# A new order of work within each step of an attention stage, with its first normalisation a batch ahead

## The chip, the cores and the metric

The kernel runs on one core of a Trainium2 chip. The core has five engines that each take their instructions in order: TensorE (PE; its weight loads are listed apart as PEld), VectorE (DVE), ScalarE (ACT), GpSimd (POOL) and SyncE (SP), which here only issues DMAs. They wait for one another by semaphores. The metric is the device time of one execution in microseconds. Before the change three runs took 587.1, 587.2 and 587.76 us; the median is 587.2.

## The reference

A gated cross-attention followed by a gated mixture of experts, each with a residual. Cut to what matters:

```python
def layernorm(x): return (x - mean(x)) / sqrt(var(x) + 1e-5)

# x, ctx: 16 batches of 128 rows of 256; 8 heads of 32
def attention(q, kv, mask):
    qp, kp, vp = q @ Wq + bq, kv @ Wk + bk, kv @ Wv + bv
    w = einsum('bidh,bodh->bioh', qp, kp) / sqrt(32)
    w = softmax(where(mask == 0, -1e10, w), axis=keys)
    return einsum('bioh,bodh->bidh', w, vp) @ Wo + bo

def experts(x):                                  # 8 experts, the best 2 of each row
    bids = sigmoid(x @ conf_w.T + conf_b) * wealth
    best, which = top_k(bids, 2)
    combine = one_hot(which) weighted by softmax(best)
    return sum over e of combine[e] * ((silu(x @ gate[e].T) * (x @ up[e].T)) @ down[e].T)

x = x + tanh(g_xattn) * attention(layernorm(x), ctx, mask)
x = x + tanh(g_ffn) * experts(layernorm(x))
```

## The kernel before

The program has two stages with a barrier between them. The attention stage (`phase_a`) handles the 16 batches of 128 rows one after another: 128 rows lie on the 128 partitions. It ends with each row written, by indirect DMA, into a table in device memory sorted by expert. The expert stage (`phase_b`) walks that table in blocks of 128 rows and is the same before and after.

The attention stage is software-pipelined by hand. Each engine has a function `step(k)` that is called for k = 0 to 19 and lists what that engine does in step k: the scores of batch k, the rest of the attention of batch k-1, the second normalisation and the expert confidences of batch k-2. In every even step from 4 on a pair of batches is routed (`choose`, called `front`: nine small VectorE pieces), and in every odd step from 5 on the slots of that pair are weighed (`weigh_up`, called `back`: eight pieces). The order of work on an engine is the order of the lines in its `step`; nothing else moves instructions.

One batch goes through these operations. The names are those of the functions; several engines have a function of the same name, which is that engine's part.

- `norm_1` (VectorE) scales x by its statistics into `xn`. The statistics come from `stats_1`, `moments_1`, `variances_1` (VectorE) and the power -1/2 from `rstd_1` (GpSimd, for a pair of batches). TensorE transposes `xn` into a bank, `norm_1_turned` (ScalarE) copies it out, and `queries` (TensorE) multiplies it by Wq. `keys` and `values` (TensorE) use the context, which is loaded already transposed.
- `queries_keys` (VectorE) adds the biases and scales; `masks` (TensorE) puts the additive mask into the four score banks and `scores` adds the products of queries and keys.
- `tops` (VectorE) takes the row maxima, `exponents` (ScalarE) does eight exponentials with sums.
- `weights_turned` (TensorE) transposes the weights in two halves, copied out by `turned_0` and `turned_1` (ScalarE). The first half's bank also takes the transposed `xn` of the next batch, the second half's bank the transposed rows of the second normalisation, so each of these transpositions waits for such a copy.
- `sums` and `sums_wide` (VectorE) invert the row sums and spread them over 256 columns (`rinv_w`); TensorE transposes them (`sums_turned`) and ScalarE copies them out. `attended` (TensorE, then VectorE) multiplies weights and values and scales the result; `attention_out` multiplies by Wo.
- `residual` (VectorE) adds x; `stats_2`, `moments_2`, `variance_2` (VectorE), `rstd_2` (GpSimd) and `norm_2` (VectorE) make the second normalisation, the tile `rows`. TensorE transposes it, `norm_2_turned` (ScalarE) copies it, `confidence` multiplies it by the confidence weights.
- `slots` (TensorE, then VectorE) counts the rows per expert; `scatter` (GpSimd) issues four indirect DMAs for a pair.

Beside this, in steps 4, 6, 8 and 10 ScalarE rounds a piece of the first expert's weights (`round_piece`, L112) ahead of `turned_0`, and GpSimd then subtracts it from the original (`split_piece`, L116). In even steps GpSimd also makes the additive mask of the next pair (`additive_mask`). In step 0 VectorE builds the bias rows and clears a weight buffer (`biases`).

Of the kernel before, what the change touches and what calls it, by code (L numbers as in the profile page):

```python
# [123 lines left out]
def phase_a(nc, a_ctx, g):  # L124
# [118 lines left out]
    def _(sp):  # L243
# [23 lines left out]
        load_x(3)  # L267
        sp.wait_ge(const_pool, 2)
# [32 lines left out]
    def _(pool):  # L301
# [85 lines left out]
    def _(act):  # L387
# [53 lines left out]
        def step(k):  # L441
            if is_row(k - 2):
                norm_2_turned(k - 2)
            if is_row(k):
                values(k)
                norm_1_turned(k)
            if is_row(k - 1):
                turned_1(k - 1)
                sums_turned(k - 1)
# [11 lines left out]
            if is_row(k):  # L461
                turned_0(k)

        for k in STEPS:
            step(k)

    @block.tensor
    def _(pe):
# [87 lines left out]
        def confidence(b):  # L556
            pe.wait_ge(x2t_ok, b + 1)
            pe.wait_ge(t1_ok, min(b + 2, B))
# [5 lines left out]
        def step(k):  # L564
            if k == 0:
                pe.wait_ge(keys_ld, 16)
            if is_row(k):
                keys(k)
                if k == 0:
                    pe.wait_ge(const_ld, 16 * N_CONST)  # L570
                    for kk in range(KD):
                        ins = pe.matmul(ps_y, b_cols[:, 2 * KD + kk:2 * KD + kk + 1].to_broadcast([P, P]),
                                        wo_s[:, kk, :], start=(kk == 0), stop=(kk == KD - 1))
                    ins.then_inc(bias_ps, 1)
                values(k)
            if is_row(k - 1):
                pe.wait_ge(exp_ok, 2 * k - 1)
                after(pe, rt_ok, k - 1)
                weights_turned(k - 1, 0, ps_t0, t0_ps)
            if is_row(k - 2):  # L580
                pe.wait_ge(xn2_ok, k - 1)
                after(pe, ez_ok, k - 2)
                turned(ps_x2t, rows[:, (k - 2) // 2 % ROWS_RING, k % 2, 0, :], x2t_ps)
            if back_pair(k) is not None:
                slots(back_pair(k))
            if is_row(k):
# [5 lines left out]
                turned(ps_xt, xn[:, k % 2, :], xt_ps)  # L592
            if is_row(k - 1):
                pe.wait_ge(exp_ok, 2 * k)
                after(pe, x2t_ok, k - 1)
                weights_turned(k - 1, 1, ps_t1, t1_ps)
            if is_row(k):
                queries(k)
            if is_row(k - 1):
                sums_turned(k - 1)  # L600
                attended(k - 1)
            if is_row(k):
                scores(k)
            if is_row(k - 2):
                confidence(k - 2)
            if is_row(k - 1):
                attention_out(k - 1)

        for k in STEPS:
# [5 lines left out]
    def _(dve):  # L615
# [170 lines left out]
        variances_1(0)  # L786
        dve.wait_ge(const_ld, 16 * N_CONST)
# [21 lines left out]
        def step(k):  # L809
            front = choose(front_pair(k)) if front_pair(k) is not None else 9 * (lambda: None,)  # L810
            back = weigh_up(back_pair(k)) if back_pair(k) is not None else 8 * (lambda: None,)
            if is_row(k - 2):
                norm_2(k - 2)
            back[1]()
            front[0]()
            if is_row(k):
                norm_1(k)
            back[0]()
            front[1]()
            back[2]()  # L820
            if is_row(k - 1):
                sums(k - 1)
            front[2]()
            back[3]()
            if is_row(k - 1):
# [475 lines left out]
```

## Time and profile before

| | |
|---|---|
| median of three runs | 587.2 us (587.1 to 587.76) |
| the profiled execution | 586.08 us, span 584.3 us, mean granted clock 0.954 |
| TensorE, its weight loads | busy 509.2 us (87%), 418.8 us (72%) |
| VectorE, ScalarE, GpSimd | busy 295.6 us (51%), 250.9 us (43%), 203.6 us (35%) |
| chain of waits | TensorE 60% of the span, all of it in the expert stage |

The span runs from the first to the last instruction of the core; the time of the run has 1.8 us around it. Shares are of the whole span, so they mix the attention stage (up to about 190 us) with the expert stage. A bracket at the end of a timeline row gives how long the engine stood idle before the instruction, and what ended the wait. Matmul ends are modelled.

### The profile page before, as it was taken

How to read it: one execution, taken by the hardware profiler on the slowest of the kernel's cores; microseconds unless marked ns; L12 is line 12 of the kernel's file. 1: busy time of each engine (PE TensorE's matmuls, PEld its weight loads, DVE VectorE, ACT ScalarE, POOL GpSimd, SP SyncE). 2: the span in 40 equal slices, each digit the busy share in tenths (PEclk: the TensorE clock that was granted, in tenths of full speed). 3: DMA queues.
4: the chain of work that ended last, by engine and by line, in shares of the span. 5: the costliest groups of instructions: out<-in, count | busy, mean ns of one | idle time of the engine just before them, and what ended most of it. 6: DMA issues, size and time to landing. Idle time of an engine off the chain costs nothing.

```text
span 584.3 us, 12035 instructions
## 1 busy us (share of the span) xinstructions
PE 509.2 (87%) x3223; PEld 418.8 (72%) x3224; DVE 295.6 (51%) x714; ACT 250.9 (43%) x660; POOL 203.6 (35%) x232
## 2 busy tenths in 40 slices
PE   4498898989950699989999999998999999999992
PEld 3377676767730477868888888887788888888871
DVE  1655877777742587683333333338533333333331
ACT  1346657576530576662323333327533333233230
POOL 3002355453335187392121221216832222121212
PEclk9789999999965699999999999999999999999996
DMA  8604122211112797771111211154311111111111
GB/s 294 237 29 137 48 90 94 71 38 47 47 55 82 213 313 249 234 243 27 27 27 27 27 27 27 27 174 114 99 27 28 27 27 27 27 27 27 29 25 18
DMA packets 26459, 49.86 MB, mean 85 GB/s; under 512 B 3264, under 2 KB 22848, under 8 KB 24384
## 3 DMA queue, kind: packets, MB, share of 16 engines
q1 hardware_dynamic: 17840, 32.57, 16.9%
q0 software_dynamic: 7296, 9.47, 9.6%
q10 hardware_dynamic: 1296, 7.48, 4.0%
q8 instruction: 13, 0.21, 0.2%
q14 instruction: 14, 0.11, 0.1%
HBM read 36.76 MB, written 12.75 MB: 85 GB/s over the span
## 4 chain that ended last, share of the span: by engine, by line
PE 60%; issue 2%; DVE 1%; DMA 1%; ACT 1%; POOL 0%; DVEq 0%; SPq 0%; POOLq 0%; ACTq 0%
PE ps_g L1018 19%; PE ps_u L1018 18%; PE ps_y L1034 11%; PE ps_t L1024 5%; PE ps_y L1033 5%; PE ps_x L1008 1%; PE ps_y L1036 1%; DVE meta L1164 1%; DMA out<-y_out,ids 1%; DVE x_lo L1166 1%; ACT x_hi L1092 1%; DMA xb<-expert_rows 0%; POOL out L1220 0%; POOL y_out L1236 0%; DVEq L1084 0%
## 5 line engine op out<-in xcount | busy, mean ns | idle before, releaser
L1171 DVE TENSOR_TENSOR act_s<-silu,ps_u 128x512 f32<-128x512 f32 x76 | 52.2, 687 | 176.5 <-ACT silu L1096 176.5
L1096 ACT ACTIVATE silu<-ps_g 128x512 f32<-128x512 f32 x76 | 45.4, 598 | 190.5 <-PE ps_u L1018 190.5
L1034 PE MATMUL ps_y<-w_dn,a_hi 128*128 (+1 forms) x312 | 117.3, 404 | 1.0 <-DVE y_ring L1182 1.0
L1235 POOL CAST ids<-meta 128x1 int32 x39 | 10.2, 261 | 200.6 <-DVE y_ring L1182 198.2
L1033 PE MATMUL ps_y<-w_dn,a_lo 128*128 (+1 forms) x273 | 79.6, 292 | 0.0
L1220 POOL DMA_INDIRECT out<-y_out,ids x40 | 64.6, 1615 | 30.7 <-POOL y_out L1236 30.4
L1018 PE MATMUL ps_g<-w_hi,x_hi 128*128 128x512 f32 x152 | 62.3, 410 | 8.0 <-DVE x_lo L1166 8.0
L1034 PEld LDWEIGHTS ps_y<-w_dn,a_hi 128*128 128x128 f32 x312 | 58.8, 189 | 9.7 <-DVE y_ring L1182 1.2
L1018 PE MATMUL ps_g<-w_hi,x_lo 128*128 128x512 f32 x152 | 60.9, 401 | 0.0
L1018 PE MATMUL ps_u<-w_hi,x_hi 128*128 128x512 f32 x152 | 60.7, 399 | 0.0
L1018 PE MATMUL ps_g<-w_lo,x_hi 128*128 128x512 f32 x152 | 60.5, 398 | 0.0
L1018 PE MATMUL ps_u<-w_lo,x_hi 128*128 128x512 f32 x152 | 60.3, 397 | 0.0
L1018 PE MATMUL ps_u<-w_hi,x_lo 128*128 128x512 f32 x152 | 60.0, 395 | 0.0
L1033 PEld LDWEIGHTS ps_y<-w_dn,a_lo 128*128 128x128 f32 x273 | 51.4, 188 | 1.8
L1175 DVE TENSOR_TENSOR a_lo<-ps_t,a_hi 128x512 fp32r<-128x512 f32 x77 | 52.5, 681 | 0.1
L406 ACT ACTIVATE pr<-ps_s,ntop 128x128 f32<-128x128 f32 x128 | 45.1, 378 | 14.8 <-DVE ntop L644 14.8
L116 POOL TENSOR_TENSOR w_dn<-raw,w_dn 128x1024 fp32r<-128x1024 f32 x16 | 42.8, 2682 | 22.4 <-ACT w_dn L112 22.4
L1100 ACT ACTIVATE a_hi<-ps_t 128x512 fp32r<-128x512 f32 x77 | 46.2, 600 | 0.0
L1024 PE MATMUL ps_t<-ident,act_s 128*128 128x128 f32 x308 | 46.1, 272 | 0.0
L338 POOL TENSOR_TENSOR rstd<-mv,minus_half 128x1 f32<-128x1 f32 x16 | 9.0, 563 | 93.3 <-DVE mv L681 93.3
L1024 PEld LDWEIGHTS ps_t<-ident,act_s 128*128 128x128 f32 x308 | 37.3, 141 | 5.2
L1018 PEld LDWEIGHTS ps_g<-w_hi,x_hi 128*128 128x128 f32 x152 | 28.9, 190 | 16.6 <-DVE x_lo L1166 10.7
(156 smaller groups left out, 943.7 us busy)
## 6 DMA issues: line engine op xcount, KB each, us to landing
raw<-in_w_experts SPq DMA_DIRECT2D x8, 2048.0 KB, 8.7
raw<-in_w_experts ACTq DMA_DIRECT2D x7, 1024.0 KB, 5.3
xb<-expert_rows SPq DMA_DIRECT2D x39, 129.0 KB, 2.1
x_all<-in_x SPq DMA_DIRECT2D x16, 128.0 KB, 2.2
ctx_s<-in_ctx_t SPq DMA_DIRECT2D x16, 128.0 KB, 2.1
out<-x SPq DMA_DIRECT2D x16, 128.0 KB, 1.7
expert_rows<-pad_rows SPq DMA_DIRECT2D x8, 129.0 KB, 2.7
mask_s<-in_mask SPq DMA_DIRECT2D x8, 128.0 KB, 2.3
```

The lines of the kernel that those rows point to most:

```text
L116: eng.tensor_tensor(lo, src, hi.bitcast(F32), ALU.subtract).then_inc(done, 1)
L406: ins = act.activation(pr[:, b % 2, h, :], ps_s[:, j, m * S:(m + 1) * S], ACT.Exp, bias=ntop[:, b % 2, h:h + 1], accum_out=rsum[:, b % 2, ...
L1018: ins = pe.matmul(bank[:, :], x_part[:, kk, :], w_part[:, at:at + CH], start=(i == 0), stop=(i == len(passes) - 1))
L1024: ins = pe.transpose(ps_t[c][:, n * P:(n + 1) * P], act_s[c][:, n * P:(n + 1) * P], ident[:, :])
L1033: pe.matmul(ps_y2[:, 0:DM], a_lo[c][:, n, :], w[:, 0:DM], start=False, stop=False)
L1034: ins = pe.matmul(ps_y2[:, :], a_hi[c][:, n, :], w, start=(k == 0), stop=(k == KI - 1))
L1096: act.activation(silu[c][:, :], ps_g[c][:, :], ACT.Silu).then_inc(silu_ok, 1)
L1100: act.activation(a_hi[c][:, :, :].rearrange("p k s -> p (k s)"), ps_t[c][:, :], ACT.Copy).then_inc(a_hi_ok, 1)
L1171: dve.tensor_tensor(act_s[c][:, :], silu[c][:, :], ps_u[c][:, :], ALU.mult).then_inc(act_ok, 1)
L1175: dve.tensor_tensor(a_lo[c][:, :, :].rearrange("p k s -> p (k s)"), ps_t[c][:, :], a_hi[c][:, :, :].rearrange("p k s -> p (k s)").bitcast( ...
L1220: pool.indirect_dma_start(out[:, :], bass.IndirectOffsetOnAxis(ap=ids[:, 0:1].bitcast(U32), axis=0), y_out[:, :], None, compute_op=ALU.add ...
L1235: pool.tensor_copy(ids[:, :], meta[:, bass.ds(at(), 1), 1:2].rearrange("p a b -> p (a b)")).then_inc(ids_ok, 1)
```

## The change

On VectorE, `norm_1` moves from batch k in step k to batch k+1, with its statistics and the load of x one batch earlier too, and `rstd_1` and `variances_1` from odd to even steps. `norm_2` moves from the head of the step to behind the widened sums, and the scaling in `attended` from before `tops` to behind it. The pieces of `back` and `front` keep their order among themselves. On TensorE the step begins with the masks and the transposition of `xn`; the transposition of `rows` goes behind `queries`, `attended` behind `scores`, `keys` and `values` are those of batch k+1, and the first half of batch k's weights is turned at the end of step k. On ScalarE `norm_1_turned` comes first and `values` of batch k+1 last. `sums_wide` is a maximum of two equal inputs in place of a copy.

```diff
@@ SyncE: one more x ahead
+        load_x(4)
...
-            if is_row(k + 4):
-                load_x(k + 4)
+            if is_row(k + 5):
+                load_x(k + 5)
@@ GpSimd step
-            if k % 2 == 1 and is_row(k + 1):
-                rstd_1((k + 1) // 2)
+            if k % 2 == 0 and is_row(k + 2):
+                rstd_1((k + 2) // 2)
@@ ScalarE step
-            if is_row(k - 2):
-                norm_2_turned(k - 2)
             if is_row(k):
-                values(k)
                 norm_1_turned(k)
             if is_row(k - 1):
                 turned_1(k - 1)
+            if is_row(k - 2):
+                norm_2_turned(k - 2)
+            if is_row(k - 1):
                 sums_turned(k - 1)
...
                 turned_0(k)
+            if is_row(k + 1):
+                values(k + 1)
@@ TensorE step: one line for its order
+                pe.wait_ge(t1_ok, min(k, B))
...
@@ VectorE, widening
-            dve.tensor_copy(rinv_w[:, :].rearrange("p (m j d) -> p m j d", m=KD, j=4),
-                            rinv[:, :].rearrange("p (j m) -> p m j", m=KD).unsqueeze(3).to_broadcast([P, KD, 4, D]))               .then_inc(rinv_ok, 1)
+            wide = rinv[:, :].rearrange("p (j m) -> p m j", m=KD).unsqueeze(3).to_broadcast([P, KD, 4, D])
+            dve.tensor_tensor(rinv_w[:, :].rearrange("p (m j d) -> p m j d", m=KD, j=4), wide, wide, ALU.max)\
+               .then_inc(rinv_ok, 1)
@@ VectorE prologue
+        norm_1(0)
+        stats_1(2)
+        moments_1(2)
@@ VectorE step
-            if is_row(k):
-                norm_1(k)
...
+            if is_row(k):
+                tops(k)
             if is_row(k - 1):
                 attended(k - 1)
...
+            if is_row(k + 1):
+                norm_1(k + 1)
...
-            if k % 2 == 1 and is_row(k + 1):
-                variances_1((k + 1) // 2)
+            if k % 2 == 0 and is_row(k + 2):
+                variances_1((k + 2) // 2)
```

TensorE before, from `scores(4)` to the masks of step 5. L510 is `scores`, L559 and L561 `confidence`, L544 and L546 `attention_out`, L481 `keys`, L486 `values`, L517 a half of the turned weights, L473 a transposition, L552 and L553 `slots`, L502 the masks:

```order
61 L510 MATMUL ps_s<-qk_t 128x128 x8
62 L559 MATMUL bank<-bias,ones 128x8
63 L561 MATMUL bank<-w_rest_s,xn_t 128x8 x2
64 L544 MATMUL bank<-bias,ones 128x256
65 L546 MATMUL bank<-w_rest_s,att_t 128x256 x2
66 L481 MATMUL bank<-ctx_s,w_keys_s 128x128 x4
67 L486 MATMUL bank<-w_rest_s,ctx_s 128x256 x2
68 L517 MATMUL bank<-ident,pr 128x128 x4
69 L473 MATMUL bank<-ident,rows 128x128 x2
70 L552 MATMUL bank<-oh_b,ltri 128x16
71 L553 MATMUL bank<-run,ones 128x16
72 L502 MATMUL ps_s<-mask_b,ident_b 128x256 x4
```

TensorE now, from `scores(4)` to the transposition of `xn` in step 5; the line numbers are those of the changed file (`scores` L514, `attended` L540, `confidence` L562 and L564, `keys` L485, `attention_out` L548 and L550, `values` L490, turned weights L521, masks L506, transposition L477):

```order
60 L514 MATMUL ps_s<-qk_t 128x128 x8
61 L540 MATMUL bank<-pr_t,v_s 32x128 x8
62 L562 MATMUL bank<-bias,ones 128x8
63 L564 MATMUL bank<-w_rest_s,xn_t 128x8 x2
64 L485 MATMUL bank<-ctx_s,w_keys_s 128x128 x4
65 L548 MATMUL bank<-bias,ones 128x256
66 L550 MATMUL bank<-w_rest_s,att_t 128x256 x2
67 L490 MATMUL bank<-w_rest_s,ctx_s 128x256 x2
68 L521 MATMUL bank<-ident,pr 128x128 x4
69 L506 MATMUL ps_s<-mask_b,ident_b 128x256 x4
70 L477 MATMUL bank<-ident,xn 128x128 x2
71 L556 MATMUL bank<-oh_b,ltri 128x16
```

The transposition of `rows` is gone from between the turned weights and the masks (it stands behind `queries` now), `attended` has come behind `scores`, `keys` ahead of `attention_out`, and `slots` behind the transposition of `xn`.

VectorE before, at the head of step 5, up to its `queries_keys` (L639). L688 is `norm_2`, L751 the sum of weights (`back`), L633 `norm_1`, L746 `slots`, L755 positions, L649 `sums`, L759 a piece of `back`, L654 `sums_wide`:

```order
88 L688 TENSOR_SCALAR rows<-x,mv,rstd 128x2x256
89 L751 TENSOR_SCALAR wsum<-ratio 128x2
90 L633 TENSOR_SCALAR xn<-x_all,mv,rstd 128x256
91 L746 TENSOR_TENSOR at_e<-oh,bank 128x32
92 L755 TENSOR_REDUCE pos_f<-at_e 128x4
93 L649 RECIPROCAL rinv<-rsum 128x8
94 L759 RECIPROCAL wrec<-wsum 128x2
95 L654 COPY rinv_w<-rinv 128x256
96 L639 SCALAR_TENSOR_TENSOR qk_t<-bank,bqk_c 128x512
```

VectorE now at the same place:

```order
92 L758 TENSOR_SCALAR wsum<-ratio 128x2
93 L655 RECIPROCAL rinv<-rsum 128x8
94 L753 TENSOR_TENSOR at_e<-oh,bank 128x32
95 L661 TENSOR_TENSOR rinv_w<-rinv 128x256
96 L762 TENSOR_REDUCE pos_f<-at_e 128x4
97 L695 TENSOR_SCALAR rows<-x,mv,rstd 128x2x256
98 L766 RECIPROCAL wrec<-wsum 128x2
99 L645 SCALAR_TENSOR_TENSOR qk_t<-bank,bqk_c 128x512
```

`norm_2` and the widening now stand behind `slots` (the write of `at_e`), which waits for TensorE; `norm_1` is no longer here.

GpSimd before, from `rstd_2` (L338) of step 4 to the end of step 5. L325 is the additive mask, L344 the row numbers, L116 the weight split, L334 `rstd_1`, L355 the scatter:

```order
33 L338 TENSOR_TENSOR rstd<-mv,minus_half 128x1
34 L325 TENSOR_SCALAR mask_b<-mask_s 128x256
35 L344 COPY rows<-token 128x4
36 L116 TENSOR_TENSOR w_lo<-raw,w_hi 128x1024
37 L338 TENSOR_TENSOR rstd<-mv,minus_half 128x1
38 L334 TENSOR_TENSOR rstd<-mv,minus_half 128x2
39 L355 DMA expert_rows<-rows,pos 17408x258 x4
```

GpSimd now, the same two steps (the `rstd_2` of step 3 is in the first row's x2):

```order
31 L339 TENSOR_TENSOR rstd<-mv,minus_half 128x1 x2
32 L335 TENSOR_TENSOR rstd<-mv,minus_half 128x2
33 L326 TENSOR_SCALAR mask_b<-mask_s 128x256
34 L345 COPY rows<-token 128x4
35 L116 TENSOR_TENSOR w_lo<-raw,w_hi 128x1024
36 L339 TENSOR_TENSOR rstd<-mv,minus_half 128x1
37 L356 DMA expert_rows<-rows,pos 17408x258 x4
```

`rstd_1` has moved from the odd step, ahead of the scatter, into the even step, ahead of the mask and the split.

## Rows read from the trace of the kernel before

**Rows 1.** Timeline, step 7: start, duration, engine, line, operation, tiles, count, [idle before].

```profile
86.16 0.73 PE L510 MATMUL ps_s<-qk_t 32*128 32x128 f32 x16
...
90.97 0.64 ACT L413 ACTIVATE pr_t<-bank 128x512 f32<-128x512 f32 x1
...
91.58 0.44 PE L473 MATMUL bank<-ident,rows 128*128 128x128 f32 x2 [0.96 <-DVE rows L688]
...
92.30 0.38 PE L473 MATMUL bank<-ident,xn 128*128 128x128 f32 x2
```

**Rows 2.** Timeline, step 8, in which a weight piece is rounded.

```profile
94.46 0.64 PE L536 MATMUL bank<-pr_t,v_s 128*32 128x128 f32 x16
...
95.09 0.73 PE L510 MATMUL ps_s<-qk_t 32*128 32x128 f32 x16
95.24 0.42 DVE L660 TENSOR_TENSOR att_t<-bank,rinv_t 128x256 f32<-128x256 f32 x1
...
95.90 1.23 DVE L644 TENSOR_REDUCE ntop<-ps_s 128x8 f32<-128x1024 f32 x1
...
96.24 0.27 PE L544 MATMUL bank<-bias,ones 128*128 128x256 bf16 x1
...
98.97 0.60 PE L517 MATMUL bank<-ident,pr 128*128 128x128 f32 x4
99.11 0.56 POOL L338 TENSOR_TENSOR rstd<-mv,minus_half 128x1 f32<-128x1 f32 x1 [2.42 <-DVE mv L681]
...
99.76 1.09 POOL L325 TENSOR_SCALAR mask_b<-mask_s 128x256 bf16<-128x256 int32 x1
...
100.95 0.64 ACT L413 ACTIVATE pr_t<-bank 128x512 f32<-128x512 f32 x1
...
101.19 2.35 POOL L116 TENSOR_TENSOR w_lo<-raw,w_hi 128x1024 fp32r<-128x1024 f32 x1
...
101.57 2.12 DVE L654 COPY rinv_w<-rinv 128x256 f32<-128x256 f32 x1
...
101.73 0.41 PE L473 MATMUL bank<-ident,xn 128*128 128x128 f32 x2 [0.31 <-ACT pr_t L413]
...
103.81 0.69 DVE L639 SCALAR_TENSOR_TENSOR qk_t<-bank,bqk_c 128x512 f32<-128x512 f32 x1
```

**Rows 3.** Timeline of VectorE: `tops` of batch 9 and of batch 15.

```profile
105.48 1.23 DVE L644 TENSOR_REDUCE ntop<-ps_s 128x8 f32<-128x1024 f32 x1
...
159.45 1.23 DVE L644 TENSOR_REDUCE ntop<-ps_s 128x8 f32<-128x1024 f32 x1
```

**Rows 4.** Timeline of VectorE in steps 0 to 2: the cleared buffer, then two `tops`.

```profile
22.92 3.47 DVE L806 MEMSET w_dn<- 128x4096 f32 x1 [0.80 <-issue]
...
32.95 1.22 DVE L644 TENSOR_REDUCE ntop<-ps_s 128x8 f32<-128x1024 f32 x1 [0.45 <-PE ps_s L510]
...
41.37 1.23 DVE L644 TENSOR_REDUCE ntop<-ps_s 128x8 f32<-128x1024 f32 x1 [0.22 <-PE ps_s L510]
```

**Rows 5.** The instructions of L654, the widening: shortest, median, longest in ns.

```profile
L654 DVE COPY rinv_w<-rinv x16: 285/545/2154, 27.3 to 164.3; 128x256 f32<-128x256 f32 x16
```

**Rows 6.** Line 116 in the expert stage: VectorE's durations, then timeline of both engines.

```profile
L116 DVE TENSOR_TENSOR w_lo<-raw,w_hi x28: 1210/1218/2117, 197.6 to 412.1; 128x1024 fp32r<-128x1024 f32 x28
...
246.66 5.76 POOL L116 TENSOR_TENSOR w_dn<-raw,w_dn 128x1024 fp32r<-128x1024 f32 x2 [2.01 <-ACT w_dn L112]
...
251.74 2.90 DVE L116 TENSOR_TENSOR w_lo<-raw,w_hi 128x1024 fp32r<-128x1024 f32 x2 [0.34 <-ACT w_hi L112]
```

**Rows 7.** Busy time by stretch: engines, then granted clock, DMA share, GB/s.

```profile
22.00:27.20 5.20, 0.00 (x0) 0.00 (x0) 4.36 (x6) 0.03 (x1) 0.00 (x0) 0.52 0.87 353
```

**Rows 8.** Timeline of the tail: `residual(15)`, `slots(6)`, the first of the last scatters.

```profile
170.29 0.48 DVE L667 SCALAR_TENSOR_TENSOR x<-bank,tanh_g,x_all 128x256 f32<-128x256 f32 x1 [1.90 <-PE bank L546]
...
173.71 0.19 DVE L746 TENSOR_TENSOR at_e<-oh,bank 128x32 f32<-128x32 f32 x1 [0.75 <-PE bank L553]
...
175.66 1.04 POOL L355 DMA_INDIRECT expert_rows<-rows,pos  x1 [3.37 <-DVEq L778]
```

More of the change, by code:

```diff
@@ L462, in step @@
                 turned_0(k)
+            if is_row(k + 1):
+                values(k + 1)
+        values(0)
         for k in STEPS:
@@ L564, in step @@
         def step(k):
-            if k == 0:
-                pe.wait_ge(keys_ld, 16)
-            if is_row(k):
[L568 to L585, printed above, removed]
             if is_row(k):
@@ L592, in step @@
                 turned(ps_xt, xn[:, k % 2, :], xt_ps)
+            if back_pair(k) is not None:
+                slots(back_pair(k))
             if is_row(k - 1):
                 pe.wait_ge(exp_ok, 2 * k)
-                after(pe, x2t_ok, k - 1)
+                after(pe, ez_ok, k - 2)
                 weights_turned(k - 1, 1, ps_t1, t1_ps)
@@ L598, in step @@
                 queries(k)
+            if is_row(k - 2):
+                pe.wait_ge(xn2_ok, k - 1)
+                pe.wait_ge(t1_ok, min(k, B))
+                after(pe, ez_ok, k - 2)
+                turned(ps_x2t, rows[:, (k - 2) // 2 % ROWS_RING, k % 2, 0, :], x2t_ps)
             if is_row(k - 1):
                 sums_turned(k - 1)
-                attended(k - 1)
             if is_row(k):
                 scores(k)
+            if is_row(k - 1):
+                attended(k - 1)
             if is_row(k - 2):
                 confidence(k - 2)
+            if is_row(k + 1):
+                keys(k + 1)
             if is_row(k - 1):
                 attention_out(k - 1)
+            if is_row(k + 1):
+                values(k + 1)
+            if is_row(k):
+                pe.wait_ge(exp_ok, 2 * k + 1)
+                after(pe, rt_ok, k)
+                weights_turned(k, 0, ps_t0, t0_ps)
+        pe.wait_ge(keys_ld, 16)
+        keys(0)
+        pe.wait_ge(const_ld, 16 * N_CONST)
+        for kk in range(KD):
+            ins = pe.matmul(ps_y, b_cols[:, 2 * KD + kk:2 * KD + kk + 1].to_broadcast([P, P]),
+                            wo_s[:, kk, :], start=(kk == 0), stop=(kk == KD - 1))
+        ins.then_inc(bias_ps, 1)
+        values(0)
         for k in STEPS:
@@ L811, in step @@
             back = weigh_up(back_pair(k)) if back_pair(k) is not None else 8 * (lambda: None,)
+            back[1]()
+            front[0]()
+            if is_row(k - 1):
+                sums(k - 1)
+            back[0]()
+            front[1]()
+            if is_row(k - 1):
+                sums_wide(k - 1)
+            back[2]()
+            front[2]()
             if is_row(k - 2):
                 norm_2(k - 2)
-            back[1]()
-            front[0]()
-            if is_row(k):
-                norm_1(k)
[L818 to L823, printed above, removed]
             back[3]()
-            if is_row(k - 1):
-                sums_wide(k - 1)
             if is_row(k):
@@ L832, in step @@
             back[4]()
+            if is_row(k):
+                tops(k)
             if is_row(k - 1):
@@ L836, in step @@
             back[5]()
-            if is_row(k):
-                tops(k)
+            if is_row(k + 1):
+                norm_1(k + 1)
             front[5]()
@@ L851, in step @@
                 stats_2(k - 1)
-            if is_row(k + 2):
-                stats_1(k + 2)
+            if is_row(k + 3):
+                stats_1(k + 3)
             front[8]()
@@ L856, in step @@
                 moments_2(k - 1)
-            if is_row(k + 2):
-                moments_1(k + 2)
+            if is_row(k + 3):
+                moments_1(k + 3)
             if is_row(k - 1):
                 variance_2(k - 1)
-            if k % 2 == 1 and is_row(k + 1):
-                variances_1((k + 1) // 2)
+            if k % 2 == 0 and is_row(k + 2):
+                variances_1((k + 2) // 2)
         for k in STEPS:
```

1 line of the change is left out of this document (removed).

## The prediction

> **What bounds the kernel now.** I read the shares of the page first, then the chain of waits, then the timeline. The table above shows TensorE busy for 87% of the span and the expert stage, from about 190 us on, filled by its matmuls. The change does not touch that stage, so all it can do is let the expert stage start earlier. The chain of waits cannot be followed back into the attention stage (it ends at the barrier between the stages), so the stage is read from the timeline, one step at a time. I measure a step from one `scores` to the next.
>
> A plain step is in [rows 1]: `scores(7)` at 86.16, `turned_0` on ScalarE at 90.97 (4.81 later), then TensorE stands still for 0.96 us until VectorE has written `rows` (that is `norm_2`), and only then come the masks and the transposition of `xn`, at 92.30. The next `scores` starts at 95.09: 8.93 us. ScalarE had been able to release `xn` at about 91.6; it was TensorE's own queue, with `norm_2`'s transposition in front, that held it. In a step that also rounds a weight piece (k = 4, 6, 8, 10; [rows 2] is k = 8) `turned_0` starts only 5.86 after `scores`, and the `xn` transposition follows 0.78 behind it. There the wait for `norm_2` is hidden by the rounding. From the `tops` of batch 8 to that of batch 9 it is 9.58 us; from batch 2 to batch 15 it is 118.08 us for 13 steps [rows 2 to 4], so the four rounding steps take 38.3 and the other nine 79.8, or 8.86 each.
>
> **The change in a plain step.** `norm_2`'s transposition goes behind `queries`, so the 0.96 us stall leaves the path. What is late next? TensorE now does, between `scores` and the first half of the turned weights (`t0`), `attended`, `confidence`, `keys`, `attention_out` and `values`. From the rows: `scores` and `confidence` 1.15 (95.09 to 96.24), `attended` at most 0.64 (I take 0.55, since its matmuls overlap the next ones), `attention_out`, `keys` and `values` 2.73 (96.24 to 98.97), `t0` itself 0.60 [rows 2]. That is 5.03, so `turned_0` starts at about 5.05 where it started at 4.81 [rows 1]: part of the gain goes to a TensorE that is now full up to there. From there the order is as in [rows 2]: 0.78 to the `xn` transposition, and from that to the next `scores` 2.79 (92.30 to 95.09, [rows 1]), with `values` and `norm_2`'s copy now off that path. Sum 5.05 + 0.78 + 2.79 = 8.62. Bounds: 8.38 if `turned_0` still starts at 4.81; 8.93 if something else takes the place of the stall. Nine steps at 8.62 instead of 8.86: 2.2 us gained.
>
> `attended` on VectorE moves behind `tops`; it then starts about 0.81 + 1.2 after `scores` and takes 0.42 [rows 2], done at 2.4, while TensorE reaches `attention_out` only at about 2.6 (1.15 + 0.55 + `keys`, a third of 2.73). Its cover is `keys`; without it the cost would be some 0.9. `norm_1`, now a batch ahead, fills VectorE time between `attended` and `residual`, which waits for TensorE; the earlier load of x on SP's queue adds one issue in the prologue, ahead of loads needed 10 us later. Both cost nothing there.
>
> **The change in a rounding step.** ScalarE's sequence exponents, rounding, `turned_0` stays, so 5.86 + 0.78 + 2.79 = 9.43 would be the step; `slots` now stands between the `xn` transposition and the second half of the turned weights, ahead of `queries`, for which I add 0.1 to 0.2. I take 9.65: four times 9.65 against 38.3 loses 0.3.
>
> Here lies the risk. VectorE's `slots`, which waits for TensorE, now stands ahead of the widening, of `norm_2` and of `queries_keys`. TensorE reaches it at 5.86 + 0.78 + about 0.6 = 7.2, so the widening runs near 7.35 and `norm_2` between 7.8 and 8.3; `queries_keys` is due at 5.86 + 0.78 + 2.08 = 8.72 (101.73 to 103.81). On GpSimd the step now holds five things: `rstd_2`, which starts 2.87 behind `attention_out` (96.24 to 99.11), at 5.5; `rstd_1`, moved here from the odd step, about 0.7 more; the mask at 6.9, 1.09 long; and the weight split 1.43 behind the mask's start, at 8.3, 2.35 long. So VectorE's `norm_2` gets in 0 to 0.5 us before the split. I take it that it does.
>
> **The widening.** As a copy it took 0.285 at best and 2.15 at worst [rows 5]. The long ones are those that met the split: 101.57 + 2.12 ends 0.15 behind GpSimd's 101.19 + 2.35 [rows 2]. Yet `queries_keys` followed at once at 103.81 and `queries` was only just done, so the hold cost little. As a maximum of two equal inputs it takes about 0.42 (`attended`, of the same 128x256, [rows 2]): 0.13 dearer alone. That two inputs in SBUF do not free it from GpSimd is shown in the expert stage: a subtraction of two SBUF tiles takes 1.22 us on VectorE in the median, but two of them took 2.90 from 251.74 on, because GpSimd's pair, begun at 246.66, ran until 252.42 [rows 6]. I count nothing for the widening: in a plain step it is ready over 1 us before TensorE's transposition of it comes up.
> The Trainium skill's "SBUF — State Buffer" ("Who interferes with whom") states the same as a rule, that a VectorE instruction with two SBUF inputs contends with a GpSimd instruction that reads SBUF; if the maximum needed no shared port, a rounding step could come down by the 0.15 between 9.58 and 9.43, 0.6 in all, and by this rule by nothing. Rows 6 agree with the rule.
>
> **Start and tail.** In step 0 VectorE builds the biases and clears a buffer (22.92 + 3.47, [rows 4]); TensorE idles over it and its clock falls to the lower level, 1.2 of 2.4 GHz (granted 0.52 in the mean from 22.0 to 27.2, [rows 7]). Before, `norm_1(1)`, its transposition and `queries(1)` came behind that. Now they run ahead of it (VectorE 0.3 later through `norm_1`), and behind it stand one statistics pair, the reciprocals, the widening and `queries_keys(1)`, which I put at 22.92 + 3.47 + 0.3 + 1.2 = 27.9. `tops` follows 1.67 later (103.81 to 105.48) plus some 0.4 for the low clock, at 30.0 instead of 32.95. But the clock is still low for the matmuls packed behind `scores(1)`; I put that step at 9.3 instead of 8.42 (32.95 to 41.37), so 2.0 us remain. Bounds 1 and 3.2.
>
> In the tail the last scatters run one behind another on GpSimd, from 175.66, 5.37 behind `residual(15)` at 170.29 [rows 8]. Before, VectorE's `slots(6)` waited 0.75 for TensorE, with `norm_2(15)`'s transposition in front; now `slots` goes first and only the short weighing stands behind `norm_2(15)`. I take 1.0 off the 5.37, and leave `residual(15)` where it was after its `scores` (between 0.5 later and 0.5 earlier: `norm_2(14)`'s transposition is now ahead of the turned sums).
>
> **Sum.** Start -2.0, nine plain steps -2.2, four rounding steps +0.3, tail -1.0: -4.9 us. The profiled execution took 586.08 (span 584.3), 1.1 under the median of 587.2; the difference is carried over to the median: 582.3 us.
>
> **Rivals.**
> *The split comes first (slower).* If `norm_2` reaches the port after GpSimd has begun the split, it is held to the split's end as the copy was: 8.3 + 2.35 + 0.15 = 10.8, then `queries_keys` at 10.9 and `scores` 0.7 later, 11.65 instead of 9.65. Four times 2.0 is 8.0: 590.3 us, slower than before. It decides where `norm_2` starts after 8.3; two of the four would give 586.3. For it speaks how thin the margin is; against it, that the mask and the small copy ahead of the split must themselves wait for whatever VectorE has begun.
> The same page of the Trainium skill says that a VectorE `tensor_scalar` can enter the two-port mode and that the later of the two blocks fully; `norm_2` is one.
> *Nothing measurable.* The plain steps stay at 8.86 (TensorE's packed run, or scatters that hold `norm_2`, replace the stall), the start keeps 1.0 and the tail is even: -1.0, or about 586.2.
> *More than forecast.* `t0` is never last: nine steps at 8.38 (-4.4), start -3.2, tail -1.5, rounding steps as before: -9.1, 578.1.
>
> **Chances.** Forecast (579 to 585.5) 0.55; more than forecast 0.08; nothing measurable 0.14; split first 0.17; a low clock in steps where TensorE now waits 1.1 us for `turned_0`, or something I did not see, 0.06. A change under 0.2% (1.2 us) cannot be told from none. So faster 0.63, same 0.14, slower 0.23. The range that holds 8 in 10 runs from 577.5 to 590; the forecast's own is 579 to 585.5.
>
> **What would show it.** In the profile after: plain steps of about 8.6 with `turned_0` some 5.05 after `scores` and no TensorE wait for `rows`; `tops(1)` near 30; in the rounding steps `norm_2` under 0.8 us and done before the split starts. A `norm_2` of over 2 us there, ending with the split, is the first rival; plain steps still near 8.9 are the second. Wrong altogether would be a TensorE wait that names `keys`' load or `attended`.

## The result, and the profile after

| | before | after |
|---|---|---|
| median, lowest, highest | 587.15 (586.2 to 587.76) us | 581.62 (580.4 to 582.64) us |
| ratio of the two, 95% interval | | 0.9909 (0.9882 to 0.9935) |
| profiled execution, span | 586.08, 584.3 us | 580.4, 578.5 us |
| mean granted clock | 0.954 | 0.965 |
| TensorE, VectorE, GpSimd busy | 87%, 51%, 35% | 88%, 50%, 35% |
| end of the attention stage (the first clearing of `y_out`) | 190.68 | 184.93 |
| from there to the end of the span | 393.62 | 393.57 |

The change made the kernel 5.5 us faster; 582.3 was forecast. All of it comes from the attention stage, as the last two rows show. I divide that stage into three stretches, cut at `scores(2)` and `scores(15)`: the start 40.57 to 38.91 (-1.66), the thirteen steps 118.09 to 116.58 (-1.51), the tail 32.02 to 29.44 (-2.58). They were forecast at -2.0, -1.9 and -1.0.

A plain step after, batch 13, from the timeline of TensorE and ScalarE (start, duration, engine, line, operation, [idle before]); L514 is `scores`, L485 `keys`, L521 `t0`, L414 `turned_0`, L477 a transposition:

```profile
138.03 0.73 PE L514 MATMUL ps_s<-qk_t 32*128 32x128 f32 x16 [0.35 <-DVE qk_t L645]
...
139.75 1.14 PE L485 MATMUL bank<-ctx_s,w_keys_s 128*128 128x128 f32 x8
...
142.56 0.60 PE L521 MATMUL bank<-ident,pr 128*128 128x128 f32 x4
...
143.20 0.60 ACT L414 ACTIVATE pr_t<-bank 128x512 f32<-128x512 f32 x1 [0.21 <-PE bank L521]
...
143.94 0.41 PE L477 MATMUL bank<-ident,xn 128*128 128x128 f32 x2 [0.29 <-ACT pr_t L414]
...
146.76 0.73 PE L514 MATMUL ps_s<-qk_t 32*128 32x128 f32 x16 [0.35 <-DVE qk_t L645]
```

The stall of 0.96 for `rows` in [rows 1] is gone. But `turned_0` has moved from 4.81 to 5.17 behind `scores`, and it is now TensorE's `t0` that it waits for. The step is 8.73. What TensorE waited for in these thirteen steps, first before, then after (waiting tile and line, releaser: us in all, times, longest):

```profile
PE bank L473 <- DVE rows L688: 11.4, 13, 1.0
PE bank L473 <- ACT pr_t L413: 1.2, 4, 0.3
```

```profile
PE bank L477 <- ACT pr_t L414: 5.5, 9, 1.0
PE ps_s L514 <- DVE qk_t L645: 4.5, 13, 0.3
PE ps_s L506 <- ACT pr L407: 0.6, 4, 0.2
```

So 12.6 us of waiting became 10.6, about 2 less. TensorE's busy time grew by 0.3 (105.4 to 105.7), and the gaps too short for this list by as much, which leaves the 1.5 gained. The removed wait of 11.4 came back as a wait for the turned weights (four of 1.0 in the rounding steps, five of 0.3) and as 0.35 in every step for `qk_t`, which `attended` used to fill on TensorE.

A rounding step after (k = 8) and the top of the next, all engines; L326 is the mask, L661 the widening, L695 `norm_2`, L116 the split, L769 a running count of `back`, L650 `tops`:

```profile
92.81 0.73 PE L514 MATMUL ps_s<-qk_t 32*128 32x128 f32 x16 [0.35 <-DVE qk_t L645]
...
98.66 0.63 ACT L414 ACTIVATE pr_t<-bank 128x512 f32<-128x512 f32 x1
...
99.71 1.09 POOL L326 TENSOR_SCALAR mask_b<-mask_s 128x256 bf16<-128x256 int32 x1
100.03 0.42 DVE L661 TENSOR_TENSOR rinv_w<-rinv 128x256 f32<-128x256 f32 x1
100.46 0.63 DVE L695 TENSOR_SCALAR rows<-x,mv,rstd 128x512 f32<-128x512 f32 x1
...
101.10 2.35 POOL L116 TENSOR_TENSOR w_lo<-raw,w_hi 128x1024 fp32r<-128x1024 f32 x1
102.12 1.36 DVE L769 TENSOR_TENSOR run<-run,oh_b 128x8 bf16<-128x8 bf16 x1
102.26 0.73 PE L514 MATMUL ps_s<-qk_t 32*128 32x128 f32 x16 [0.35 <-DVE qk_t L645]
...
103.40 1.21 DVE L650 TENSOR_REDUCE ntop<-ps_s 128x8 f32<-128x1024 f32 x1
```

`norm_2` is done before the split starts, in all four such steps: it starts 0.59 to 0.66 ahead of the split and ends 0.01 or 0.02 ahead of it. The widening, held for 2.12 in [rows 2], runs at 0.42 inside the mask. What meets the split now is a count of 128x8 elements: it ends 0.03 behind the split, takes 1.36 where it takes 0.15 alone, and pushes `tops` to 1.14 behind `scores` where 0.80 is usual. In this kernel that costs under 0.1 a step, because `t0` is late anyway.

Start and tail after, the answers to [rows 4], [rows 7] and [rows 8]: cleared buffer, TensorE's transposed sums, two `scores`; then two stretches (engines, granted clock, DMA share, GB/s); then `attention_out(15)`, `residual(15)`, the first of the last scatters.

```profile
23.20 3.47 DVE L816 MEMSET w_dn<- 128x4096 f32 x1 [0.80 <-issue]
...
28.00 0.69 PE L528 MATMUL bank<-ident,rinv_w 128*128 128x128 f32 x2 [4.10 <-DVE rinv_w L661]
28.62 1.24 PE L514 MATMUL ps_s<-qk_t 32*128 32x128 f32 x16
...
38.91 0.73 PE L514 MATMUL ps_s<-qk_t 32*128 32x128 f32 x16 [0.35 <-DVE qk_t L645]
...
27.20:33.00 5.80, 5.00 (x44) 3.97 (x45) 3.17 (x7) 2.20 (x12) 2.28 (x3) 0.50 0.39 105
155.00:166.00 11.00, 7.42 (x83) 5.06 (x82) 7.17 (x32) 5.80 (x25) 4.32 (x5) 1.00 0.13 47
...
163.83 1.03 PE L550 MATMUL bank<-w_rest_s,att_t 128*128 128x256 f32 x4
...
164.90 0.48 DVE L674 SCALAR_TENSOR_TENSOR x<-bank,tanh_g,x_all 128x256 f32<-128x256 f32 x1 [0.74 <-PE bank L550]
...
169.13 1.04 POOL L356 DMA_INDIRECT expert_rows<-rows,pos  x1 [2.13 <-DVEq L785]
```

`tops(1)` came at 29.93 (30.0 was forecast), but TensorE came out of a wait of 4.10 and the clock was at its lower level, 1.2 GHz, until about 33; the step behind it took 10.29 by `scores`. In the tail the clock stays at 2.4 GHz up to 166.

### The profile page after: what moved, and what is told of

Read it like the earlier page. It is cut to its first block, busy times and chain, and to the rows that moved or that the text cites. A ratio compares the mean times of both kernels' runs of the same rounds, so it can differ in the third digit from the quotient of the medians.

```text
span 578.5 us, 12019 instructions
## 1 busy us (share of the span) xinstructions
PE 508.3 (88%) x3223; PEld 418.1 (72%) x3224; DVE 287.3 (50%) x714; ACT 250.5 (43%) x660; POOL 204.7 (35%) x232
## 3 DMA queue, kind: packets, MB, share of 16 engines
q1 hardware_dynamic: 17840, 32.57, 17.1%
## 4 chain that ended last, share of the span: by engine, by line
PE 61%; issue 2%; DVE 1%; DMA 1%; ACT 1%; POOL 0%; DVEq 0%; SPq 0%; POOLq 0%; ACTq 0%
PE ps_g L1028 19%; PE ps_u L1028 18%; PE ps_y L1044 11%; PE ps_t L1034 5%; PE ps_y L1043 5%; PE ps_x L1018 1%; PE ps_y L1046 1%; DVE meta L1174 1%; DMA out<-y_out,ids 1%; DVE x_lo L1176 1%; ACT x_hi L1102 1%; DMA xb<-expert_rows 0%; POOL out L1230 0%; POOL y_out L1246 0%; DVEq L1094 0%
## 5 line engine op out<-in xcount | busy, mean ns | idle before, releaser
L116 POOL TENSOR_TENSOR w_dn<-raw,w_dn 128x1024 fp32r<-128x1024 f32 x16 | 42.8, 2685 | 22.1 <-ACT w_dn L112 22.1
L1028 PEld LDWEIGHTS ps_g<-w_hi,x_hi 128*128 128x128 f32 x152 | 28.9, 190 | 16.4 <-DVE x_lo L1176 10.6
L116 DVE TENSOR_TENSOR w_lo<-raw,w_hi 128x1024 fp32r<-128x1024 f32 x28 | 34.6, 1276 | 6.9 <-ACT w_hi L112 6.8
```

Source lines behind the costliest of these rows:

```text
L116: eng.tensor_tensor(lo, src, hi.bitcast(F32), ALU.subtract).then_inc(done, 1)
L1028: ins = pe.matmul(bank[:, :], x_part[:, kk, :], w_part[:, at:at + CH], start=(i == 0), stop=(i == len(passes) - 1))
```

## The experiments

Each kernel ran beside the kernel before on the same chip. The table gives, from each trace, the start of `scores(2)` and `scores(15)`, the length of plain and rounding steps and of the steps behind a rounding (from one `scores` to the next), and the end of the stage; then the time against the kernel before. The step behind the first rounding is left out of its column where it is as short as a plain one.

| kernel | scores(2) | plain | rounding | behind it | scores(15) | stage end | us against before, ratio |
|---|---|---|---|---|---|---|---|
| before | 40.57 | 8.61-8.96 | 9.59 | 8.93 | 158.66 | 190.68 | |
| after | 38.91 | 8.73 | 9.45 | 8.79 | 155.49 | 184.93 | -5.5, 0.9909 (0.9882-0.9935) |
| copy_back | 38.71 | 8.73 | 9.46 | 9.03 | 156.01 | 185.30 | -5.2, 0.9913 (0.9892-0.9934) |
| max_only | 39.91 | 8.60-8.96 | 9.71 | 8.94 | 158.49 | 191.39 | +1.2, 1.0023 (1.0013-1.0033) |
| turn_rows_first | 39.94 | 10.01-10.29 | 10.30 | 10.20 | 172.63 | 206.57 | +16.0, 1.0281 (1.0262-1.0301) |
| norm_1_late | 40.20 | 8.73-8.87 | 9.45 | 8.79 | 156.96 | 185.99 | -3.0, 0.9947 (0.9926-0.9968) |
| start_old_order | 39.29 | 8.73 | 9.45 | 8.79 | 155.89 | 184.89 | -6.5, 0.9891 (0.9873-0.9910) |
| tail_old_order | 38.85 | 8.73 | 9.46 | 8.78 | 155.44 | 188.09 | -3.5, 0.9947 (0.9928-0.9965) |
| split_early | 38.73 | 8.74 | 10.68 | 8.73 | 160.03 | 189.17 | -0.7, 0.9985 (0.9962-1.0008) |
| t0_first | 38.73 | 8.41-8.51 | 9.46 | 8.74 | 153.72 | 182.84 | -7.0, 0.9876 (0.9855-0.9896) |
| memset_pool | 33.04 | 8.73 | 9.46 | 8.79 | 149.63 | 179.01 | -11.6, 0.9797 (0.9780-0.9813) |
| round_early | 38.63 | 8.73 | 8.73 | 9.42 | 154.86 | 183.77 | -5.6, 0.9905 (0.9887-0.9923) |
| three_edits | 33.15 | 8.41-8.51 | 8.50 | 8.41 | 143.02 | 171.84 | -17.1, 0.9709 (0.9685-0.9734) |
| four_edits | 35.48 | 8.42-8.51 | 8.51, then 9.43-9.57 | 8.42 | 148.39 | 177.49 | -12.2, 0.9784 (0.9768-0.9801) |

### The widening

```diff
-  dve.tensor_tensor(rinv_w, wide, wide, ALU.max)     # after
+  dve.tensor_copy(rinv_w, wide)                      # copy_back
```

> The changed kernel with the widening of the reciprocals as a copy again; all else as changed. In the changed kernel's trace the maximum of step 9 runs from 100.03 for 0.42 us while GpSimd's mask runs from 99.71 to 100.80, norm_2 starts at 100.46 and GpSimd's split at 101.10. Theory A (as forecast: the form of the widening is worth nothing): 581 to 582 us, step 8 to 9 still 9.45 from scores to scores. Theory B (the maximum is what lets norm_2 in before the split): the copy is held to the mask's end at about 100.8, done near 101.0, norm_2 comes behind the split's start and is held to its end; each of the four rounding steps grows by about 2.0 us, together 8: about 589.5 us, with a norm_2 of over 2 us that ends with the split.

By the time the two are not told apart. The trace of the kernel with the copy does show a difference; mask and widening of its step 8:

```profile
99.76 1.40 POOL L326 TENSOR_SCALAR mask_b<-mask_s 128x256 bf16<-128x256 int32 x1
...
100.07 0.29 DVE L660 COPY rinv_w<-rinv 128x256 f32<-128x256 f32 x1
```

The copy is cheaper than the maximum (0.29 against 0.42), but in three of the four rounding steps the mask beside it takes 1.40 instead of 1.09 (in step 4 it keeps 1.08 beside the same copy). In those three the split starts 0.3 later, the count is held longer, and the next step takes 9.03 instead of 8.79: 0.24 in three steps, under 1 us.

The other way round, the kernel before with only the maximum (max_only):

> The kernel before with one edit: the reciprocal sums are widened by the maximum of the view with itself, the order of work is untouched. In the four rounding steps the widening there stands inside GpSimd's split of 2.35 us. Theory A (an operation with two inputs in the on-chip buffer is held to the end of the split, as the small running update of the changed kernel was at 1.37 us for 0.15): the maximum takes about 2.1 us in these four steps too, they stay at 9.58 us from scores to scores, 586 to 588 us. Theory B (the maximum runs beside GpSimd's work at 0.42 us, as it did beside the mask in the changed kernel): the four steps fall to about 8.9 us, 4 x -0.7 = -2.8, about 584 us.

```profile
82.11 2.35 POOL L116 TENSOR_TENSOR w_lo<-raw,w_hi 128x1024 fp32r<-128x1024 f32 x1
...
82.51 2.23 DVE L655 TENSOR_TENSOR rinv_w<-rinv 128x256 f32<-128x256 f32 x1
```

The maximum is held to the end of the split as the copy was (84.74 against 84.46), the rounding steps take 9.71, and the kernel is 0.2% slower than before. So the widening was worth nothing where it stood; what freed it was its place ahead of the split, and there the maximum is slightly the better form by the traces.

### The transposition of `rows`

turn_rows_first puts `norm_2` and its transposition back to the head of the step, on three engines, with TensorE's `slots` ahead of it, and leaves the rest of the new order.

```diff
 TensorE
+  turned(ps_x2t, rows...)      # ahead of masks(k)
   masks(k)
...
   queries(k)
-  turned(ps_x2t, rows...)
```

> The changed kernel with the transposition of rows back at the head of TensorE's step (slots ahead of it, since VectorE's slots stand ahead of the masks' step), its copy first on ScalarE and norm_2 first on VectorE, as before; attended, keys and t0 stay where the change put them. Theory A (that transposition is what the plain step gained from; attended behind tops is only affordable because of it): residual now comes 3.87 us after scores, so norm_2 ends near 6.7, the transposition of xn starts near 7.4 instead of 5.92, plain steps take about 10.2 instead of 8.75 and rounding steps about 10.2 instead of 9.45: about +16 us, 597 us, slower than the kernel before. Theory B (the stall was never on the path): plain steps stay at 8.75 to 8.9, 581.5 to 583.

```profile
66.50 0.55 DVE L696 TENSOR_SCALAR rows<-x,mv,rstd 128x512 f32<-128x512 f32 x1 [0.58 <-POOL rstd L339]
...
67.10 0.44 PE L477 MATMUL bank<-ident,rows 128*128 128x128 f32 x2 [1.29 <-DVE rows L696]
```

Plain steps grew by about 1.47 and rounding steps by 0.85, 16.1 us in thirteen steps, as theory A had it. The kernel is slower than before, and slower than theory A's 597 us, as the start lost 1.0 more and the tail 4.5 (33.94 against 29.44). With `scores` at 60.35, `norm_2` starts at +6.15; in the kernel before `norm_2` started at +4.82 (90.98; the wait that it ends is in [rows 1]). The other moves, `attended` behind `tops` and `attention_out` behind `keys`, make `norm_2` 1.3 us later, as `residual` comes 3.87 behind `scores` where it came 2.60. They are affordable only because its transposition moved behind `queries`. So the order is one piece, and its parts cannot be priced one by one.

### The normalisation a batch ahead

```diff
-  norm_1(k + 1)      # middle of step k
+  norm_1(k)          # head of step k, from k = 1
```

> The changed kernel with one part undone: from step 1 on the first normalisation of batch k is issued at the head of VectorE's step k instead of in the middle of step k-1; loads, statistics and everything else stay ahead as they are. Theory A (the part is worth nothing by itself between batches: in a plain step the transpose of xn starts 5.9 us behind the scores, held by turned_0, and VectorE has 1.15 us to spare between the second normalisation and TensorE's use of it): steps stay at 8.74 and 9.45, the start behaves as with the old order there, 580.5 to 582 us. Theory B (the 0.40 us of it stand ahead of the widening and the second normalisation on the path): 0.3 to 0.4 a step in thirteen steps, about 586 us.

The steps keep their lengths, but for one of 8.80 and one of 8.87, which is theory A; the start loses 1.29 (`scores(2)` at 40.20). The time lost lies between the 1.06 at the stage end and the 2.5 that the two differences from before give, which is more than theory A allowed; the six runs lie from 581.2 to 584.2 us, so its size stays open.

start_old_order delays `norm_1(1)` alone, behind the biases and the clearing.

> The changed kernel, with norm_1(1) behind the biases and the cleared buffer in step 0, as before. Theory A (the start gained because queries(1) ran ahead of the cleared buffer; the low clock that follows then ate part of it): scores(1) near 31.3 instead of 28.62 and scores(2) near 40.5 instead of 38.91, so +1.6 us: 583.2 us. Theory B (the start gained nothing by itself): scores(2) stays near 38.9, 581.6 us.

Theory A fell, and theory B was near. `scores(1)` came 1.83 later (30.45), but `scores(2)` only 0.38, and the time is not worse at all. (In four traces that share the changed kernel's start `scores(2)` lies between 38.63 and 38.91.)

```profile
26.41 0.69 PE L477 MATMUL bank<-ident,xn 128*128 128x128 f32 x2 [4.66 <-DVE xn L639]
...
30.45 1.10 PE L514 MATMUL ps_s<-qk_t 32*128 32x128 f32 x16 [0.36 <-DVE qk_t L645]
...
32.05 1.16 PE L485 MATMUL bank<-ctx_s,w_keys_s 128*128 128x128 f32 x8
```

TensorE wakes at 26.41 instead of 28.00 and does the transposition and `queries(1)` at the lower clock; by `keys` (1.16; in the changed kernel 2.08) the clock is back. In the changed kernel that early work is done before the wait, and what runs at 1.2 GHz instead is `scores`, `attended` and `keys`, all on the path.

### The clearing

```diff
-  dve.memset(w_dn...)       # VectorE, step 0
+  pool.memset(w_dn...)      # GpSimd, ahead of step 0
```

> The changed kernel with one edit: the clearing of the expert buffer (3.47 us on VectorE at 23.20, on which the widening of batch 0 and so TensorE wait) is issued on GpSimd, which is idle from 13.8 to 27.5 us. Theory A (it stands on the path of the start, and the fall of the granted clock to 0.50 from 27.2 to 33.0 us follows from the wait of TensorE that it makes): scores(1) at about 24.6 instead of 28.62 (-4.0), the step behind it 8.8 instead of 10.29 (-1.5): about 576 us. Theory B (the clock falls all the same, or another wait takes its place): scores(2) at best 4 earlier, 577.5 to 581.6 us.

```profile
13.71 3.51 POOL L367 MEMSET w_dn<- 128x4096 f32 x1
...
24.59 0.73 PE L515 MATMUL ps_s<-qk_t 32*128 32x128 f32 x16 [0.47 <-DVE qk_t L646]
...
27.20:33.00 5.80, 5.29 (x35) 4.05 (x33) 3.34 (x11) 4.62 (x20) 0.58 (x1) 1.00 0.94 345
```

Theory A, and 1 us more: `scores(1)` at 24.59, the clock granted in full, the next step 8.45. At `scores(2)` the clearing had cost 5.9 us, 1.84 of them in the step that ran at the lower clock (10.29).

### The tail

tail_old_order keeps the old order in the last attention step (k = 16) alone.

> The changed kernel, with only step 16 in the old order: TensorE turns rows of batch 14 ahead of the second half of the weights of batch 15, ScalarE copies in that order, VectorE does norm_2(14) first. Theory A (residual(15) came 2.2 us earlier because the old order made TensorE wait twice, which cost 0.6 us by itself and then the clock, which fell before attended(15)): residual(15) goes back to about 11.6 us behind scores(15), with matmuls of attention_out at the low clock (1.9 instead of 1.03 us for four), about +2.2 us: 583.8 us. Theory B (the 2.2 us come from the order alone, by waits): residual(15) about 10 us behind scores(15) with the clock still granted, +0.6: 582.2 us.

```profile
161.66 0.44 PE L479 MATMUL bank<-ident,rows 128*128 128x128 f32 x2 [1.95 <-DVE rows L706]
...
162.67 1.09 PE L523 MATMUL bank<-ident,pr 128*128 128x128 f32 x4 [0.56 <-ACT xn_t L429]
...
166.56 1.91 PE L552 MATMUL bank<-w_rest_s,att_t 128*128 128x256 f32 x4
...
168.52 0.48 DVE L685 SCALAR_TENSOR_TENSOR x<-bank,tanh_g,x_all 128x256 f32<-128x256 f32 x1 [1.89 <-PE bank L552]
155.00:166.00 11.00, 7.22 (x75) 5.08 (x74) 5.52 (x21) 5.38 (x23) 4.38 (x5) 0.84 0.14 49
```

Theory A by the time (583.61 us), and the stage ends 3.16 later. The row to see is the wait of 1.95 for `rows`: in step 16 no `xn` comes behind it. The second half of the turned weights starts at 162.67 (160.50 in the changed kernel), the clock falls, and `attention_out(15)` takes 1.91 instead of 1.03. `residual(15)` is 13.08 behind `scores(15)`, against 9.41; theory A had 11.6. In the kernel before, where the granted clock was 0.69 from 163 to 170, `attention_out(15)` took as long:

```profile
168.34 1.91 PE L546 MATMUL bank<-w_rest_s,att_t 128*128 128x256 f32 x4
```

### The split

```diff
-  additive_mask(); tokens(); scatter(); split_piece()
+  split_piece(); additive_mask(); tokens(); scatter()
```

> The changed kernel with one edit: in the four rounding steps GpSimd's split is issued ahead of the mask, so that it runs from about 3.4 us to 5.75 us before the end of the step, when VectorE comes to the widening and the second normalisation. Theory A (these two are held to the end of the split): the widening or norm_2 ends about 1.2 us later, VectorE reaches qk_t that much later, the four steps go from 9.45 to about 10.6 us, +4.8 us in all: about 586.4 us, the gain of the change nearly gone. Theory B (nothing is held; or what is held is not on the path): 581.6 us, within 0.6.

```profile
101.78 2.34 POOL L116 TENSOR_TENSOR w_lo<-raw,w_hi 128x1024 fp32r<-128x1024 f32 x1
...
102.21 2.19 DVE L661 TENSOR_TENSOR rinv_w<-rinv 128x256 f32<-128x256 f32 x1
```

Theory A: 1.2 us in each of four steps, and the gain of the change is not told from nothing (0.9962 to 1.0008). This is the mechanism of the prediction's first rival, with the widening held in place of `norm_2`.

### TensorE's queue, the rounding, and both together

```diff
-  values(k + 1); weights_turned(k, 0)            # TensorE, end of step k
+  weights_turned(k, 0); values(k + 1)            # t0_first
-  confidence(); exponents(); ratios(); round_piece()   # ScalarE
+  round_piece(); confidence(); exponents(); ratios()   # round_early
```

> The changed kernel with one edit: TensorE takes the transposes of the first half of the weights (t0) ahead of the values of the next batch, instead of behind them. Theory A (in a plain step it is TensorE's queue, not the exponents, that sets turned_0 at 5.17 us behind the scores; forecast 5.05): turned_0 comes about 0.33 earlier, plain steps 8.74 to about 8.4, nine of them: -3.0, about 578.6 us. Theory B (ScalarE's eight exponents set it, or the values then delay the masks and the first transpose by as much): 581.6 within 0.6.

Plain steps fell to 8.42, as theory A has it. The four behind a rounding stayed at 8.67 to 8.74, since `tops` is late there behind the held count; hence half of the 3.0.

> The changed kernel with one edit: in the four rounding steps ScalarE rounds its expert piece (1.09 us) between the turned sums and the confidence, where it idles 1.77 us, instead of behind the exponents. Theory A (the 0.71 us by which a rounding step, 9.45, is longer than a plain one, 8.74, is this operation ahead of turned_0): the four steps fall to about 8.75, -2.8, about 578.8 us. Theory B (the length comes from GpSimd's split and what VectorE waits for it): they stay at 9.4, 581.6 within 0.6.

The rounding steps did fall to 8.73, and the time did not. The next step took it back, 9.42 instead of 8.79. The split and the running count of that kernel, and the `tops` behind it (`scores` at 101.09):

```profile
100.57 2.34 POOL L116 TENSOR_TENSOR w_lo<-raw,w_hi 128x1024 fp32r<-128x1024 f32 x1
...
100.95 1.98 DVE L769 TENSOR_TENSOR run<-run,oh_b 128x8 bf16<-128x8 bf16 x1
102.86 1.21 DVE L650 TENSOR_REDUCE ntop<-ps_s 128x8 f32<-128x1024 f32 x1
```

The count of 128x8 is held for 1.98 us and `tops` starts 1.77 behind `scores`. Theory B had named the right place, but the wrong step.

> The changed kernel with three edits at once: buffer clearing on GpSimd, t0 ahead of the values, rounding ahead of the confidence. Theory A (they stand at different places of one path and add): -6.5 and -1.9 as measured, -2.8 for the rounding, and -1.3 since t0 then sets the rounding steps too: about 569 us. Theory B (with TensorE's queue out of the way the running update, held to the end of GpSimd's split, delays the tops of four steps by 0.35 us and the rest is overtaken by something else): 571 to 573 us.

Clearing, `t0` and rounding together (three_edits) gave 568.52 us (568.11 to 570.31), theory A, the fastest kernel here. The edits add up to more than their own gains (6.1, 1.5 and 0.1 by the table), as the count now starts 0.04 ahead of the split and comes free:

```profile
92.15 0.15 DVE L770 TENSOR_TENSOR run<-run,oh_b 128x8 bf16<-128x8 bf16 x1
...
92.19 2.35 POOL L116 TENSOR_TENSOR w_lo<-raw,w_hi 128x1024 fp32r<-128x1024 f32 x1
```

> As the kernel with three edits, and GpSimd's split at the head of its rounding steps, about 1.2 to 3.6 us behind the scores, where VectorE's operations read a PSUM bank, instead of at their end. Theory A (the split holds only VectorE operations whose two inputs both lie in the on-chip buffer; the running update comes free, about 0.3 us in four steps): about 1.2 us under the kernel with three edits. Theory B (it holds any operation with two tensor inputs, attended's product among them, from 2.2 to 3.6 us): 0.5 to 1 us more in each of the four steps, 2 to 4 us over it.

With the split at the head of GpSimd's step the kernel lost 5 us of that. VectorE's `attended` and `norm_1` in steps 4 and 8:

```profile
53.47 2.35 POOL L116 TENSOR_TENSOR w_lo<-raw,w_hi 128x1024 fp32r<-128x1024 f32 x1 [3.51 <-ACT w_hi L112]
...
54.25 0.41 DVE L668 TENSOR_TENSOR att_t<-bank,rinv_t 128x256 f32<-128x256 f32 x1
...
54.87 1.11 DVE L640 TENSOR_SCALAR xn<-x_all,mv,rstd 128x256 f32<-128x256 f32 x1
...
89.79 3.01 DVE L640 TENSOR_SCALAR xn<-x_all,mv,rstd 128x256 f32<-128x256 f32 x1
```

Neither theory: `attended`, with one input in PSUM, runs free inside the split, but `norm_1`, with a single tensor input in SBUF, is held (0.40 in the changed kernel; in step 8 the split ran from 90.27 to 92.63). In three of the four steps that cost 0.9 to 1.1. The other 2.3 us between the two traces are there at `scores(2)` already: TensorE's first matmuls came 0.3 later, and from 20.80 to 24.50 the granted clock was 0.54, where three_edits had 1.00 from 20 to 25. Why it fell in the one and not in the other is not shown. The medians differ by 5 too.

## Why the prediction was right, and where not

- *The expert stage only starts earlier.* Right: its length changed by 0.05.
- *Plain steps 8.86 to 8.62, -2.2.* The mechanism held (no wait for `rows`, TensorE full up to `t0`), the size did not: 8.75 in the mean, -0.9. The term that was off is `turned_0`, forecast at 5.05 and found at 5.17. It was added up from single durations; `scores` to `keys` is 1.72, from there to `t0` 2.81, to `turned_0` 0.64, each 0.02 to 0.08 more than assumed. t0_first shows that this queue sets the step.
- *Rounding steps +0.3.* Wrong in sign: 9.45, -0.6 for four. The 0.1 to 0.2 set aside for `slots` ahead of `queries` did not arise; 9.43 was the sum without it.
- *`norm_2` gets in before the split.* Right in all four: it starts 0.59 to 0.66 ahead, where 0 to 0.5 was forecast. The argument against the rival, that GpSimd's small copy ahead of the split waits for `norm_2`, fits the rows too: that copy takes 0.26 or 0.27 beside `norm_2` and 0.19 where `norm_2` ended ahead of it (three steps of copy_back). split_early shows what a split ahead of the widening costs. There the split stands 1.5 us earlier than the rival had it, so the rival's own 2.0 a step was not tried.
- *The widening counts nothing.* Right to under 1 us. The reason given, that two inputs in SBUF are held by GpSimd, holds for the split (max_only, 2.23) and only in part for the mask. Where the maximum began 0.3 us or more behind the mask's start it took 0.42, as it does with GpSimd idle (at 153.26 in the changed kernel); in turn_rows_first it began 0.01 to 0.03 behind it and took 0.65 to 0.67. The Trainium skill's "SBUF — State Buffer" ("Who interferes with whom") has such an instruction contend with a GpSimd instruction that reads SBUF. The split's rows agree; the mask reads SBUF too, and its rows differ but for turn_rows_first. The same section of the Trainium skill says that a copy or a `tensor_scalar` can enter a two-port mode, in which whichever engine issues first blocks the other. `norm_1` in step 4 of four_edits, begun inside the split and ending 0.16 behind it, agrees. The rows of copy_back differ: the mask began first, and it was the mask that got longer, while the copy kept its 0.29.
- *Start -2.0.* -1.66: `tops(1)` as forecast, the low clock behind it dearer (10.29 by `scores`, 9.78 by `tops`, 9.3 forecast). What carried it was not `norm_1(1)` ahead of the clearing: start_old_order delays only that and loses 0.38 at `scores(2)`. What carried the other 1.28 was not separated: in that kernel the transposition of `xn` still comes at 26.41 (27.25 before), and `attended`, 1.08 long before, no longer stands ahead of `scores(1)`. The size is loose as well, as max_only, with the old order, has `scores(2)` at 39.91 against 40.57.
- *Tail -1.0.* The step that failed is "`residual(15)` where it was after its `scores`": it came 2.2 earlier (9.41 against 11.63), since the wait for `rows` no longer stands ahead of the turned weights and the clock stayed up (`attention_out(15)` 1.03 instead of 1.91). The scatter followed 4.23 behind `residual(15)` instead of 5.37, as forecast, but 0.8 of that was given back between the first scatter and the stage's end. Of this 0.6 lies between the last scatter and the end, a stretch of 6.05 to 6.66 in all traces here, 6.09 before and 6.66 after, so it need not be the change's. So the tail measured -2.6.

The total came out 0.7 from the forecast since these misses cancel: plain steps and start gained 1.6 less, rounding steps and tail 2.5 more. That it came so near was luck.

## What to carry to other kernels

A stall removed from an in-order queue is worth only the distance to the next thing that is late, so add up the whole queue up to that thing, and look one step further: round_early shortened four steps and lengthened the next four. Price a stall of TensorE with the clock that falls over it: the clearing of 3.47 us cost 5.9, and the last step's waits of 1.95 and 0.56 in tail_old_order cost 3.2 by the end of the stage, 2.0 by the times. Where two engines met over SBUF, the place of a short instruction mattered more than whether it was a copy or a maximum.

## What the hardware showed beside that

GpSimd's split of 2.35 us held VectorE's instructions with two tensor inputs in SBUF to its end, whatever their size: a count of 128x8 bf16 elements took 1.36 and 1.98 us instead of 0.15, a maximum 2.23 instead of 0.42. It also held a copy and a scaling, which have one such input: the widening of the kernel before took 2.12 instead of 0.29 [rows 2, 5], `norm_1` 3.01 instead of 0.40 (0.48 of that ahead of the split, beside a scatter). It did not hold `attended`, which reads PSUM and SBUF (0.41). Nor did it hold a reciprocal of 128x8 and a reduction of 128x32 elements, each with one input in SBUF: inside the split of the kernel before, at 101.35 and 101.24, they took 0.19 each, as at 138.39 and 138.29 without it.

GpSimd's mask held the maximum for about 0.25 us where the two began together (turn_rows_first), and not where the maximum came 0.3 later. The mask was itself lengthened from 1.09 to 1.40 by a copy of 0.29 that began 0.31 or 0.32 behind it, and kept 1.08 in step 4, where the copy came 0.37 behind it.
